# The last chunk's final layers and merge as plain float32 matmuls in two 128-row pieces

## What was changed

In the last chunk the right half's three layers become plain float32 matmuls on unsplit operands, in two pieces of 128 rows, each with its own PSUM bank; VectorE applies bias and ReLU for one piece, ScalarE for the other. The left half's third layer and all merge matmuls of this chunk are plain float32 too. The merge weights are centred beforehand over the output columns, and the residual of the high half is centred as well, so that the high half's sum has mean zero by rows; its residual is added by a matmul with an identity matrix, its variance comes from a ScalarE square with an accumulated sum, and ScalarE scales it from PSUM and issues its store. One square root and one reciprocal serve both halves. The low half is still added, measured and normalised on VectorE. The row biases, their split and their matmuls go.

```diff
...
+        PIECES = [slice(2 * P, 3 * P), slice(3 * P, 4 * P)]
+        piece_bank = [layer[BR1_RIGHT], layer[BR0]]
+        high_bank = [merged[:, 2, 0, :], agg[BR0][:, 0:P]]
...
-            for half in range(2):
-                at = slice(half * Q // 2, (half + 1) * Q // 2)
-                sp.wait_ge(normed_ready, LAST * Q + at.stop)
-                sp.dma_start(out_rows[LAST][:, at, :], normed[:, at, :]).then_inc(stored_last[half], 16)
+            sp.wait_ge(normed_ready, LAST * Q + Q // 2)
+            sp.dma_start(out_rows[LAST][:, 0:Q // 2, :], normed[:, 0:Q // 2, :]).then_inc(stored_last[0], 16)
...
+            nc.gpsimd.memset(identity[:, :], 1.0).then_inc(ones_ready, 1)
+            pool.wait_ge(ones_ready, 1)
+            nc.gpsimd.affine_select(identity[:, :], identity[:, :], [[1, P]], ALU.is_equal, 0.0, base=0,
+                                    channel_multiplier=-1).then_inc(identity_ready, 1)
...
+            def relu_whole(s, at, l):
                 b, bank = branch[s], layer_bank(LAST, s, l)
-                act.wait_ge(layer_done[s], l + 1)
-                nc.scalar.activation(h_hi[:, b, at], bank[:, at], ACT.Relu).then_inc(h_hi_ready[s], 1)
+                act.wait_ge(layer_done[s], LAST * LAYERS + l + 1)
+                nc.scalar.activation(h[:, b, at], bank[:, at], ACT.Relu, bias=bias[:, b, l:l + 1]
+                                     ).then_inc(h_ready[s], 1)
+            def relu_piece(piece, l):
+                act.wait_ge(piece_done[piece], l + 1)
+                nc.scalar.activation(h[:, 1, PIECES[piece]], piece_bank[piece][:, PIECES[piece]], ACT.Relu,
+                                     bias=bias[:, 1, l:l + 1]).then_inc(piece_ready[piece], 1)
...
-            relu(LAST, *br0, 2)
-            relu(LAST, *left, 1)
-            split_agg(LAST, *right)
-            relu(LAST, *left, 2)
-            relu_of_biased(*right, 0)
-            relu_of_biased(*right, 1)
-            relu_of_biased(*right, 2)
-            deviation(slice(0, Q // 2), LAST * Q + Q // 2)
-            deviation(slice(Q // 2, Q), CHUNKS * Q)
+            relu_whole(*br0, 2)
+            relu_whole(*left, 1)
+            act.wait_ge(agg1_last_done[1], 1)
+            nc.scalar.activation(h[:, 1, RIGHT], agg[BR1_RIGHT][:, RIGHT], ACT.Copy, scale=scale[:, 1:2]
+                                 ).then_inc(right_ready, 1)
+            for l in range(LAYERS):
+                relu_piece(1, l)
+            for q in range(Q // 2, Q):
+                act.wait_ge(high_done[q - Q // 2], 1)
+                nc.scalar.activation(square[:, q - Q // 2, :], high_bank[q - Q // 2], ACT.Square, scale=D ** -0.5,
+                                     accum_out=mean_var[:, q, 1:2]).then_inc(var_ready, 1)
+            act.wait_ge(var_ready, Q // 2)
+            deviation(slice(0, Q), LAST * Q + Q // 2)
+            act.wait_ge(rstd_ready, CHUNKS)
+            act.wait_ge(stored, 16 * LAST)
+            for q in range(Q // 2, Q):
+                nc.scalar.activation(normed[:, q, :], high_bank[q - Q // 2], ACT.Copy, scale=rstd[:, q:q + 1]
+                                     ).then_inc(high_normed, 1)
+            act.wait_ge(high_normed, Q // 2)
+            act.dma_start(out_rows[LAST][:, Q // 2:, :], normed[:, Q // 2:, :]).then_inc(stored_last[1], 16)
...
+            def centre_merge_weights():
+                first_w = BRANCHES * LAYERS
+                for b in range(BRANCHES):
+                    nc.vector.bn_stats(merge_stats[:, b, :], w_raw[:, first_w + b, :]).then_inc(merge_stats_ready, 1)
+                dve.wait_ge(merge_stats_ready, BRANCHES)
+                for b in range(BRANCHES):
+                    nc.vector.bn_aggr(merge_mean[:, b, :], merge_stats[:, b, :]).then_inc(merge_mean_ready, 1)
+                dve.wait_ge(merge_mean_ready, BRANCHES)
+                for b in range(BRANCHES):
+                    nc.vector.tensor_scalar(w_merge[:, b, :], w_raw[:, first_w + b, :], merge_mean[:, b, 0:1], None,
+                                            ALU.subtract).then_inc(w_merge_ready, 1)
+            def centre_high_residual():
+                half = Q // 2
+                dve.wait_ge(resid_ready, CHUNKS)
+                for i in range(half):
+                    nc.vector.bn_stats(resid_stats[:, i, :], resid[:, half + i, :]).then_inc(resid_stats_ready, 1)
+                dve.wait_ge(resid_stats_ready, half)
+                for i in range(half):
+                    nc.vector.bn_aggr(resid_mean[:, i, :], resid_stats[:, i, :]).then_inc(resid_mean_ready, 1)
+                dve.wait_ge(resid_mean_ready, half)
+                for i in range(half):
+                    nc.vector.tensor_scalar(resid[:, half + i, :], resid[:, half + i, :], resid_mean[:, i, 0:1], None,
+                                            ALU.subtract).then_inc(resid_centred, 1)
...
-            split_layer(LAST, *br0, 2)
-            split_layer(LAST, *left, 1)
-            split_agg(LAST, *right)
-            split_layer(LAST, *left, 2)
-            split_biased(*right, 0)
-            split_biased(*right, 1)
+            centre_merge_weights()
+            centre_high_residual()
+            relu_whole(*left, 2)
+            relu_piece(0, 0)
+            relu_piece(0, 1)
             add_residual_once(LAST, low, LAST)
+            relu_piece(0, 2)
             row_stats(low, LAST)
             dve.wait_ge(stats_ready, LAST * Q + low.stop)
-            split_biased(*right, 2)
             aggregate_stats(low)
-            normalize(LAST, low, LAST)
-            add_residual_once(LAST, high, CHUNKS)
-            row_stats(high, CHUNKS)
-            dve.wait_ge(stats_ready, CHUNKS * Q)
-            aggregate_stats(high)
-            normalize(LAST, high, CHUNKS)
+            dve.wait_ge(std_ready, CHUNKS)
+            nc.vector.reciprocal(rstd[:, :], std[:, :]).then_inc(rstd_ready, 1)
+            dve.wait_ge(rstd_ready, CHUNKS)
+            dve.wait_ge(stored, 16 * LAST)
+            for q in range(low.start, low.stop):
+                nc.vector.tensor_scalar(normed[:, q, :], y[:, q, :], mean_var[:, q, 0:1], rstd[:, q:q + 1],
+                                        ALU.subtract, ALU.mult).then_inc(normed_ready, 1)
...
+            def add_branch(into, s, q, begins=False, ends=False):
+                b = branch[s]
+                return nc.tensor.matmul(into, h[:, b, q * P:(q + 1) * P], w_merge[:, b, :], start=begins, stop=ends,
+                                        skip_group_check=True)
+            def high_residual(i, begins):
+                return nc.tensor.matmul(high_bank[i], identity[:, :], resid[:, Q // 2 + i, :], start=begins, stop=False,
+                                        skip_group_check=True)
+            def whole_layer(s, at, l):
+                b = branch[s]
+                nc.tensor.matmul(layer_bank(LAST, s, l)[:, at], w_raw[:, b * LAYERS + l, :], h[:, b, at],
+                                 start=True, stop=True).then_inc(layer_done[s], 1)
+            def run_pieces(l):
+                for i in range(2):
+                    if l > 0:
+                        pe.wait_ge(piece_ready[i], l)
+                    nc.tensor.matmul(piece_bank[i][:, PIECES[i]], w_raw[:, LAYERS + l, :], h[:, 1, PIECES[i]],
+                                     start=True, stop=True).then_inc(piece_done[i], 1)
...
-            pe.wait_ge(ones_ready, 1)
-            pe.wait_ge(bias_lo_ready, 1)
-            bias_into(*right, 0)
-            run_layer(LAST, *left, 2)
-            pe.wait_ge(h_lo_ready[BR0], LAST * SPLITS + SPLITS)
+            low = [merged[:, 0, q, :] for q in range(Q // 2)]
+            pe.wait_ge(h_ready[BR1], LAST * LAYERS + 2)
+            whole_layer(*left, 2)
+            pe.wait_ge(h_ready[BR0], LAST * LAYERS + 3)
+            pe.wait_ge(w_merge_ready, BRANCHES)
             pe.wait_ge(y_ready, LAST)
-            merge_hi(2, BR0, begins=True)
-            run_biased_layer(*right, 0)
-            bias_into(*right, 1)
-            merge_hi(3, BR0)
-            merge_lo(2, BR0)
-            merge_lo(3, BR0)
-            run_biased_layer(*right, 1)
-            bias_into(*right, 2)
-            for q in range(Q // 2):
-                merge_hi(q, BR0, begins=q == 0)
-                merge_lo(q, BR0)
-            pe.wait_ge(h_lo_ready[BR1], LAST * SPLITS + SPLITS)
-            for q in range(Q // 2):
-                merge_hi(q, BR1)
-                mm = merge_lo(q, BR1)
-            mm.then_inc(merge_done, 1)
-            run_biased_layer(*right, 2)
-            pe.wait_ge(h_hi_ready[BR1_RIGHT], SPLITS)
-            for q in range(Q // 2, Q):
-                merge_hi(q, BR1_RIGHT)
-            pe.wait_ge(h_lo_ready[BR1_RIGHT], SPLITS)
-            for q in range(Q // 2, Q):
-                mm = merge_lo(q, BR1_RIGHT)
-            mm.then_inc(merge_done, 1)
+            add_branch(low[0], BR0, 0, begins=True)
+            add_branch(low[1], BR0, 1)
+            pe.wait_ge(right_ready, 1)
```

(64 more changed lines are left out.)

## The program it belongs to

```python
def conv(x, a, eps, W, b):            # a: 4096 x 4096, x: 4096 x 128
    ax = a @ x
    h = ax + (1.0 + eps[0]) * ax
    for i in range(3):
        h = relu(h @ W[i].T + b[i])   # W[i]: 128 x 128
    return h

out1 = conv(x, adj, eps1, W1, b1)
out2 = conv(x2, adj, eps2, W2, b2)
y = x + concatenate((out1, out2), axis=1) @ Wm.T + bm
out = (y - mean(y)) / sqrt(var(y) + 1e-5)      # over the 128 columns
```

## Where the time went without the edit

| what | value |
|---|---|
| time, median of 3 runs (lowest, highest) | 417.46 us (417.29, 418.95) |
| profiled execution: its own time, its span | 417.19 us, 415.6 us |
| TensorE matmul busy | 405.7 us, 98% of the span |
| VectorE busy | 244.3 us, 59% |
| ScalarE busy | 208.2 us, 50% |
| chain that ended last, TensorE's share | 96% |

### Its profile

How to read it: one execution, slowest core, us unless ns; L and a number is a source line. 1 busy time by engine, 2 the same in 40 slices (tenths; PEclk the granted TensorE clock), 3 DMA queues, 4 the chain that set the end, 5 groups by cost and what they waited for, 6 DMA issues and landing times.

```text
span 415.6 us, 5550 instructions
## 1 busy us (share of the span) xinstructions
PE 405.7 (98%) x1936; PEld 338.8 (82%) x1936; DVE 244.3 (59%) x339; ACT 208.2 (50%) x274; POOL 20.8 (5%) x29
## 2 busy tenths in 40 slices
PE   7999999999999999999999999999999999999993
PEld 3888888888888888888888888888888888888992
DVE  3877774952759345691567806586184943559134
ACT  4766585623575146740677207572266524573161
POOL 1000100010000100010000200001000010002000
PEclk9999999999999999999999999999999999999998
DMA  7999875580747507394265824558055670810000
GB/s 237 385 391 387 341 262 170 193 297 0 234 171 240 214 28 264 115 307 144 86 217 167 293 95 149 188 205 278 37 205 194 217 241 2 261 43 27 25 2 26
DMA packets 25292, 76.27 MB, mean 183 GB/s; under 512 B 3200, under 2 KB 7680, under 8 KB 25280
## 3 DMA queue, kind: packets, MB, share of 16 engines
q1 hardware_dynamic: 24048, 72.17, 50.4%
q0 software_dynamic: 1232, 3.93, 2.6%
HBM read 74.00 MB, written 2.10 MB: 183 GB/s over the span
## 4 chain that ended last, share of the span: by engine, by line
PE 96%; DMA 1%; DVE 1%; SPq 1%; ACT 0%; issue 0%
PE agg L492 25%; PE agg L494 25%; PE agg L493 25%; PE agg L504 3%; PE agg L514 3%; PE agg L509 3%; PE layer L541 3%; PE layer L538 3%; PE layer L539 3%; PE merged L553 2%; DMA adj_raw<-adj_tiles 1%; PE merged L555 1%; SPq L184 0%; ACT adj_hi L250 0%; DVE stats L397 0%
## 5 line engine op out<-in xcount | busy, mean ns | idle before, releaser
L492 PE MATMUL agg<-adj_hi,x_hi 128*128 128x512 f32 (+1 forms) x488 | 183.6, 376 | 0.0
L494 PE MATMUL agg<-adj_hi,x_lo 128*128 128x512 f32 (+1 forms) x488 | 183.3, 376 | 0.0
L493 PE MATMUL agg<-adj_lo,x_hi 128*128 128x512 f32 (+1 forms) x488 | 183.2, 375 | 0.0
L352 DVE TENSOR_TENSOR adj_lo<-adj_raw,adj_hi 128x1024 fp32r<-128x1024 f32 x128 | 150.7, 1223 | 17.2 <-ACT adj_hi L250 16.2
L250 ACT ACTIVATE adj_hi<-adj_raw 128x1024 fp32r<-128x1024 f32 (+1 forms) x128 | 127.3, 1058 | 12.8 <-DMA adj_raw<-adj_tiles 9.6
L492 PEld LDWEIGHTS agg<-adj_hi,x_hi 128*128 128x128 f32 x488 | 91.8, 188 | 17.2 <-issue 0.3
L493 PEld LDWEIGHTS agg<-adj_lo,x_hi 128*128 128x128 f32 x488 | 91.8, 188 | 16.9
L494 PEld LDWEIGHTS agg<-adj_hi,x_lo 128*128 128x128 f32 x488 | 91.8, 188 | 16.6
L367 DVE TENSOR_TENSOR h_lo<-h,h_hi 128x512 fp32r<-128x512 f32 (+1 forms) x48 | 32.4, 676 | 60.1 <-ACT h L281 60.1
L359 DVE SCALAR_TENSOR_TENSOR h_lo<-agg,scale,h_hi 128x512 fp32r<-128x512 f32 (+1 forms) x17 | 12.2, 719 | 77.9 <-ACT h_hi L273 77.9
L279 ACT ACTIVATE h_hi<-layer,bias 128x512 fp32r<-128x512 f32 (+1 forms) x46 | 31.3, 680 | 52.5 <-PE layer L541 52.4
(11 more groups left out here) (77 smaller groups left out, 201.6 us busy)
## 6 DMA issues: line engine op xcount, KB each, us to landing
adj_raw<-adj_tiles SPq DMA_DIRECT2D x127, 512.0 KB, 4.5
x_raw<-x SPq DMA_DIRECT2D x32, 128.0 KB, 5.2
resid<-x POOLq DMA_DIRECT2D x8, 256.0 KB, 5.0
out<-normed POOLq DMA_DIRECT2D x7, 256.0 KB, 2.4
adj_raw<-adj_tiles SPq DMA_DIRECT2D x2, 256.0 KB, 3.0
w_raw<-w_in_out SPq DMA_DIRECT2D x1, 512.0 KB, 8.7
out<-normed SPq DMA_DIRECT2D x2, 128.0 KB, 2.2
bm_rows<-bm SPq DMA_DIRECT2D x1, 64.0 KB, 7.6
```

The source lines that it names most:

```text
L352: nc.vector.tensor_tensor(adj_lo[:, u % RING, :], adj_raw[:, u % RING, :], adj_hi[:, u % RING, :].bitcast(F32), ALU.subtract).then_inc(adj ...
L492: nc.tensor.matmul(agg[s][:, at], xh, ah, start=kt == 0, stop=False)
L493: nc.tensor.matmul(agg[s][:, at], xh, al, start=False, stop=False)
L494: mm = nc.tensor.matmul(agg[s][:, at], xl, ah, start=False, stop=kt == KT - 1)
```

## Timing with the edit

The edit saved 0.75% of the run time.

The changed kernel took 414.45 us (median of 5 runs, 413.98 to 415.25) against 417.46 us (median of 5, 416.46 to 418.95): a ratio of 0.9925, interval 0.9904 to 0.9945. That is 3.0 us less. The profiled execution took 413.98 us, its span is 412.5 us.

A forecast was written before the change was run, and what follows sets the result against it. TensorE bounds the kernel to 403.04 us, then an unoverlapped tail; 403.04 + 0.45 + 16 x 0.30 = 408.3 us, normalised rows at 410.0 instead of 412.42, 2.4 us less: 415.1 us, range 413.6 to 417.3.

The forecast's parts named there:

- The place: The change acts only in the tail behind the last aggregation matmul, which ends at 403.04 us; the part before stays alone.
- That TensorE would stay busy: Behind the last aggregation, two pieces alternate and merges fill the waits, so the length of the added plain matmuls decides.
- The length of a plain matmul: Behind the last aggregation: sixteen 128-column matmuls, each bounded by 0.22 to 0.45 us and taken as 0.30; 0.45 for the wide one.
- The price named for a slower kernel: Each plain matmul over 0.6 us, weight loads not hidden; tail grows by 2.4 us, time 419.9 us; chance of slower 0.06.
- four passes at the 0.11 us of a narrow float32r pass: Upper bound of 0.45 us per plain matmul: the matmuls end at 410.7 us, nothing is saved, time 417.4 us.
- The normalisation: After the matmuls: square 0.4 us, root 0.30, reciprocal 0.17, two scalings 0.6, hand-overs 0.2; done at 410.0 instead of 412.42.
- That the store would stay as it was: Behind the last normalised rows, some 3.2 us of store to the span's end remain unchanged.

## Afterwards

### Why the prediction was right, and where its terms were off

**Main cause.** The stretch behind the last aggregation matmul, which nothing overlaps, became shorter: 5.77 us instead of 9.38 from that matmul to the last normalised rows. Of these 3.61 us, 2.08 lie in the matmuls (aggregation to last merge 4.17 us instead of 6.25) and 1.53 in the normalisation (1.60 instead of 3.13). Plain matmuls need no high and low copies of their operands, two pieces hide each other's ReLU, and one round of root and reciprocal serves both halves. The store behind it took 0.50 us more, so the span lost 3.1 us, and the median time 3.0: 414.45 us against 417.46, ratio 0.9925 (0.9904 to 0.9945).

**The place was right.** The prediction put all of the effect into this tail, and both traces have the last aggregation end at the same time, 403.04 and 403.05 us.

**That TensorE would stay busy held, by a narrow margin.** The chain behind the last aggregation shows matmul after matmul, with no wait for another engine, up to the last merge but one. With the two identity matmuls for the residual issued three times over, the last merge came 0.84 us later, all of their length. With these matmuls left out (and the old normalisation behind them) it came no earlier, 4.16 us after the aggregation, and TensorE waited for a ReLU instead. As far as these two kernels show, the residual matmuls cost nothing where they stand.

**What shortened the matmuls.** Undone step by step, the 2.08 us divide so. With one 256-row piece in place of two of 128 rows the last merge came 0.95 us later, since each layer's ReLU of 0.48 us lay bare. With the layers not only in one piece but split into float32r parts it came another 0.18 us later: the plain form of the layers alone, with the bias matmuls gone, is worth little. The remaining 0.95 us came with the merge, which has ten plain matmuls of 0.22 us, the residual among them, in place of 24 passes of 0.11 and needs no low copy of the last ReLU. How that last part divides between length and waits was not tried.

**The length of a plain matmul was the term that was mis-sized.** It was bounded by 0.22 and 0.45 us and taken as 0.30; it is 0.22, and 0.43 for the one of 256 columns against 0.45. Over sixteen that is 1.3 us; short pauses took about 0.2 back, and the last merge ended at 407.22 us, not 408.3, so 1.1 us earlier. The price named for a slower kernel, over 0.6 us each because weight loads do not hide, did not come: a load takes 0.19 us and runs beside the matmuls ahead of it. The Trainium skill, "FP8 and Floating Point Precision", TensorE Precision Notes, gives true FP32 four passes through the array. The trace shows two records and 0.22 us for a 128-column matmul, and no run here counts the passes inside; what it rules out is four passes at the 0.11 us of a narrow float32r pass, by which nothing would have been saved.

**The normalisation was sized well.** The square, one root, one reciprocal and two scalings were taken as 1.7 us and took 1.60. There are two squares, each with a read of its sum, 0.64 us in all, but 0.23 of it runs beside the last merge. With the old normalisation put back behind the new matmuls it took 3.34 us, and the kernel 416.3 us.

**That the store would stay as it was failed.** It was carried over at 3.2 us and took 3.68. In the changed kernel an instruction fetch (one packet of DMA queue q14) falls into the two last stores, and ScalarE's lands after 3.2 us. With six VectorE instructions left out (the centring of the merge weights, off the path) there is no fetch, that store lands in 2.1 us, and the kernel took 413.71 us. The kernel with one 256-row piece has no fetch either, and its span ends 2.61 us behind the last rows, which is why it took 414.49 us in spite of its later merge; with eight idle memsets on VectorE the fetch returned, this stretch grew to 3.43 us, and it took 414.98. The kernel before has one such packet during its last store too, so the change did not bring the fetch; with it, two stores side by side end 3.68 us behind the last rows, and the last of two in a row 3.18. Why the two differ was not tried, nor what the old store takes without a fetch.

The matmuls were missed by 1.1 us on the good side, the normalisation by 0.1, the store by 0.5 us on the bad one; the forecast of 415.1 us came out 0.65 us too high. That the two larger misses partly cancel is luck.

### What to carry to other kernels

In a tail that nothing overlaps, count the hand-overs from engine to engine before the arithmetic: two half-wide pieces on two engines, each with its own PSUM bank, hid the ReLU and gave 0.95 us, and the idle slots between them took the residual for nothing. Price such a kernel up to its last landing and not to its last instruction, because 0.95 us gained in the matmuls can vanish in a store. Where two variants tie, look for an instruction fetch beside the last store: here six instructions off the path decided whether it was there.

### What the runs showed of the hardware

- A plain float32 matmul of 128 x 128 weights takes 0.22 us for 128 columns and 0.43 us for 256, in two records, at a granted clock of 1.00 in that stretch. The three float32r passes of a split product take about 0.33 us for 128 columns (3 x 0.11) and 0.36 us for 256 (3 x 0.12). So plain is the shorter form at 128 columns and split at 256, copies not counted.
- Where an instruction fetch of one packet, 0.01 MB, lay beside the two last 128 KB stores, ScalarE's landed in 2.9 to 3.2 us; without it, in 2.1. How one packet does that no run shows. It comes with VectorE's instructions: the kernels with 332 and 335 of them on record have three such packets, those with 338 to 343 have four, the last beside the last store. The Trainium skill, "Runtime: NRT & Kernel Launch", Instruction fetch mechanics, says that an engine's instruction memory is refilled in blocks over a DMA queue that its sequencer drives, and calls the cost of crossing a block mostly hidden. Here a shorter and a longer VectorE stream took the fetch away and brought it back, which agrees with the first part; at the end of a kernel it was not hidden, with 0.8 to 1.05 us more from the last rows to the span's end.
- A ScalarE square with an accumulated sum is followed by a second record, the read of the accumulator: 0.28 and 0.19 us for 128 columns.
